# Windowed attention on one core: negated maxima in sixteen rows, wide shift matmuls, and the normalising moved from VectorE to GpSimd

## The chip, the cores and the metric

The kernel runs on one core of a Trainium2 chip. The metric is the time of one execution on the device in microseconds (us), as the median of several runs. The core has five engines that run their own instruction streams and meet only at semaphores: TensorE (PE; its weight loads are shown as PEld), VectorE (DVE), ScalarE (ACT), GpSimd (POOL) and SyncE (SP), which issues the DMAs here.

## The reference

The input is x with 8 batches of 512 tokens of 128 numbers. It is normalised over the last axis, and the result goes into two branches. One is attention with 16 heads of 8 numbers and a window of 64 keys (each query sees itself and the 63 tokens before it). The other is an FFN with a router, 16 experts of width 64 and a shared expert. The output is x + s * silu(ffn).

```python
xn = layernorm(x)
q, k, v = heads(xn @ Wq.T), heads(xn @ Wk.T), heads(xn @ Wv.T)
scores = einsum('bhsd,bhswd->bhsw', q, window(k)) / 8 ** 0.5   # -inf where there is no key
s = einsum('bhsw,bhswd->bhsd', softmax(scores), window(v)).reshape(8, 512, 128) @ Wo.T
c = top4_of_two_best_groups(sigmoid(xn @ gate_kernel) + gate_bias)  # normalised, times 2.5
y = sum_e c[:, e] * (silu(xn @ w_gate[e]) * (xn @ w_up[e])) @ w_down[e]
g = silu(y + (silu(xn @ sw_gate) * (xn @ sw_up)) @ sw_down)
out = x + s * g
```

## The kernel before, in words

**First stage.** The kernel first computes the whole FFN, in 72 chunks (8 batches with 9 chunks each). For a chunk PE makes gate and up products, ACT applies SiLU, DVE multiplies (`hidden`), ACT casts the high part (L651), and POOL subtracts to get the low part (`low_part`, L502); PE then multiplies by the down weights, three chunks later. Between the chunks DVE computes the routing in pieces, the projections of q, k and v are made and written to scratch in DRAM, and POOL builds constants for the second stage. One constant is `head_row`. It is a set of 0/1 matrices, each of which picks one row of a small table and spreads it over 128 output rows. `rows_of_halves` builds it in four pieces, each one memset (L443) and two selects (L446), in the chunks 18, 20, 22 and 24 (`pass2_constants`).

**Second stage.** The attention runs over 64 blocks of 64 queries, in a software pipeline with one step per block. The 16 heads of a block are handled in two halves with 8 heads each. A half fills one PSUM bank with scores: 128 keys on the partitions, 8 heads x 64 queries on the columns. In the step of block j the engines do the following:

- PE: `scores(j)`, then `values(j-3)` (probabilities times v), then `shift(j-1)`, then one of the two parts of the output projection (`project_out` or `tokens_back`), `rows_transpose(j-4)`, and `max_transpose(j)`.
- DVE: `row_max` for both halves of j (a reduction with 32x32 transposes, L967), `denominator(j-3)` (L991), `value_sum(j-3)` (L995), `minus_max(j)` (L974), `normalise(j-3)` (L1002), `max_high(j)` (L980), `gated` or `residual` (L1010 or L1015), and `max_low(j)` (L984).
- ACT: two exponentials (L680), two small copies of the transposed output (L697), and two casts of the probabilities to f16 (L687).
- POOL: the low parts of the probabilities of both halves (L538).

**The maxima.** Softmax needs the maximum over the keys, which lie on the partitions. `row_max` gives for each 32-partition group and query a partial maximum, in 32 columns (16 heads x two halves of 32 queries). `max_transpose` turns them into `ps_mx`: 32 rows by 128 columns. `minus_max` reduces four groups of 32 columns and negates, into `nm_f`, 32 rows x 32 columns, in PSUM. `max_high` casts this to bf16, `max_low` puts what the cast lost into rows 32 and up of the same tile `nm`. `shift` then adds the negated maxima to the scores in PSUM: for each row one matmul with a matrix of `head_row` as weights and the 32 columns of `nm` as the moving side, 16 for a half.

**Order.** The order on each engine is written out by hand. Each engine waits at semaphores: `max_high` waits for `minus_max` of the same step, `minus_max` for `max_transpose`, which waits for `row_max`; `shift` waits for `max_low`; the exponentials wait for `shift`; `scores` of a later block waits for the exponentials that free its bank. The batches 1 to 7 are one hardware loop of eight steps on PE, DVE and ACT; batch 0 is written out ahead of it. On POOL the low parts are a loop over two blocks at a time. `denominator` waits until the normalising before has read the reciprocals, and `rows_transpose` waits for `normalise`.

Of the kernel before, what the change touches and what calls it, by code (L numbers as in the profile page):

```python
# [17 lines left out]
P = 128  # L18
BATCH, SEQ, D = 8, 512, 128
HEADS, HD, WINDOW = 16, 8, 64  # L20
# [16 lines left out]
BLK = WINDOW  # L37
BLOCKS = SEQ // BLK
HALVES = 2
HB = BLOCKS * HALVES  # L40
POS = HEADS // HALVES
HALF_ROWS = 2 * HEADS
PAIRS = POS // 2
PARTS = 3
VC = PARTS * HD + 1
# [12 lines left out]
LO_ROW = 32  # L58
SBANKS = 4
PBUFS = 4  # L60
# [6 lines left out]
def build(nc, x, wq, wk, wv, wo, gate_k, gate_b, w_gate, w_up, w_down, sw_gate, sw_up, sw_down, out):  # L67
    f32, f32r = mybir.dt.float32, mybir.dt.float32r
    bf16, f16 = mybir.dt.bfloat16, mybir.dt.float16
    ALU, ACT, AX = mybir.AluOpType, mybir.ActivationFunctionType, mybir.AxisListType  # L70
# [5 lines left out]
    with ctx:  # L76
        def sb(name, shape, dt):
            return ctx.enter_context(nc.sbuf_tensor(name, shape, dt))

        def sem(name):  # L80
            return ctx.enter_context(nc.semaphore(name))

        def wait(eng, s, v):

            if isinstance(v, int) and v <= 0:
                return
            eng.wait_ge(s, v)
# [17 lines left out]
        ident = sb("ident", [P, P], f32)  # L105
# [4 lines left out]
        mask_t = sb("mask_t", [P, 2 * BLK], bf16)  # L110
        mask_first = sb("mask_first", [P, 2 * BLK], bf16)
        ident_q = sb("ident_q", [P, POS, BLK], bf16)
        head_row = sb("head_row", [P, HALF_ROWS, P], bf16)
        expert_row = sb("expert_row", [2 * CPART + EXPERTS, ROUTED, P], bf16)
        expert_at = sb("expert_at", [2 * CPART + EXPERTS, EXPERTS], bf16)
        tri_g = sb("tri_g", [P, GROUPS, GROUPS], f32)
# [45 lines left out]

        v_win = [sb(f"v_win{u}", [P, 2, UNIT_BLOCKS // 2, HEADS * VC], bf16) for u in range(2)]
        mx = [sb(f"mx{p}", [P, HALF_ROWS], f32) for p in range(2)]
        nm = [sb(f"nm{p}", [P, BLK // 2], bf16) for p in range(2)]

        prob = sil + hid[0:2]
        p_hi, p_lo = ([work[:, at + p * SEQ // 2:at + (p + 1) * SEQ // 2].bitcast(f16) for p in range(PBUFS)]
                      for at in (4 * SEQ, 6 * SEQ))
        o_t, z_t = (work[:, n * SEQ:(n + 1) * SEQ] for n in range(2))  # L170
        y_out = work[:, 2 * SEQ:3 * SEQ].rearrange("p (t d) -> p t d", d=D)
        o_sum = sb("o_sum", [P, HEADS, HD], f32)
        o_norm = [sb(f"o_norm{p}", [P, D], f32) for p in range(2)]

        bank = [ctx.enter_context(nc.psum_tensor(f"bank{n}", [P, SEQ], f32)) for n in range(8)]
# [3 lines left out]
        FIRST_BANKS, FIRST_LOGITS = [ps_m, ps_g[0], ps_g[1], ps_u[1]], ps_c[0]  # L179

        ps_s, ps_pv, ps_o, ps_mx = bank[0:SBANKS], bank[4:6], bank[6], bank[7]
        o_rec = [ps[:, HEADS * VC:HEADS * VC + HEADS] for ps in ps_pv]
        nm_f = ps_mx[0:HALF_ROWS, 2 * P:2 * P + BLK // 2]


        x_in = [sem(f"x_in{b}") for b in range(BATCH)]
# [23 lines left out]
        score_ok, mx_ok, mxt_ok, nmf_ok, nmhi_ok, nm_ok, shift_ok = (sem(n) for n in  # L210
            ("score_ok", "mx_ok", "mxt_ok", "nmf_ok", "nmhi_ok", "nm_ok", "shift_ok"))
        prob_ok, phi_ok, plo_ok, pv_ok = sem("prob_ok"), sem("phi_ok"), sem("plo_ok"), sem("pv_ok")
        osum_ok, orec_ok, onorm_ok, ot_ok, otc_ok = (sem(n) for n in ("osum_ok", "orec_ok", "onorm_ok", "ot_ok", "otc_ok"))
# [180 lines left out]
        def _(pool):  # L394
            steps = [0]

            def then(ins):
# [11 lines left out]
                                         pattern=[[1, GROUPS], [-1, GROUPS]], channel_multiplier=0))  # L409
# [5 lines left out]
            for n in range(PARTS):  # L415
                rows = expert_at[n * CPART:n * CPART + EXPERTS, :]
                last = nc.gpsimd.affine_select(out=rows, in_=rows, compare_op=ALU.not_equal, fill=1.0, base=0,
                                               pattern=[[-1, EXPERTS]], channel_multiplier=1)
# [20 lines left out]
            PIECES = 4  # L439

            def rows_of_halves(n):
                cols = slice(n * HALF_ROWS // PIECES, (n + 1) * HALF_ROWS // PIECES)
                then(nc.gpsimd.memset(head_row[:, cols, :].rearrange("r h k -> r (h k)").bitcast(f32), 0.0))  # L443
                for lead in (0, LO_ROW):
                    rows = head_row[lead:lead + HALF_ROWS, cols, :]
                    then(nc.gpsimd.affine_select(out=rows, in_=rows, compare_op=ALU.not_equal, fill=1.0, base=-cols.start,  # L446
                                                 pattern=[[-1, HALF_ROWS // PIECES], [0, P]], channel_multiplier=1))

            def window_masks():
                then(nc.gpsimd.memset(mask_t[:, :], 0.0))  # L450
# [84 lines left out]
            def half_block(n, k):  # L535
                pool.wait_ge(phi_ok, n + 1)
                wait(pool, pv_ok, n - PBUFS + 1)
                nc.gpsimd.tensor_tensor(p_lo[k], prob[k][:, :], p_hi[k], ALU.subtract).then_inc(plo_ok, 1)  # L538
            for k in range(PBUFS):
                half_block(k, k)  # L540
            with pool.Fori(1, BATCH * HB // PBUFS) as i:
                for k in range(PBUFS):
                    half_block(i * PBUFS + k, k)


        @block.scalar
# [164 lines left out]
        def _(dve):  # L711
# [259 lines left out]
            def minus_max(j):  # L971
                wait(dve, nm_ok, j)
                dve.wait_ge(mxt_ok, j + 1)
                nc.vector.tensor_reduce(nm_f[:, :], ps_mx[0:HALF_ROWS, 0:P].rearrange("h (c q) -> h q c", c=4),  # L974
                                        AX.X, ALU.max, negate=True).then_inc(nmf_ok, 1)

            def max_high(j, k):
                dve.wait_ge(nmf_ok, j + 1)
                wait(dve, shift_ok, HALVES * (j - 1))
                nc.vector.tensor_copy(nm[k % 2][0:HALF_ROWS, :], nm_f[:, :]).then_inc(nmhi_ok, 1)  # L980

            def max_low(j, k):
                dve.wait_ge(nmhi_ok, j + 1)
                nc.vector.tensor_tensor(nm[k % 2][LO_ROW:LO_ROW + HALF_ROWS, :], nm_f[:, :], nm[k % 2][0:HALF_ROWS, :],  # L984
                                        ALU.subtract).then_inc(nm_ok, 1)

            def denominator(j, p):
                wait(dve, onorm_ok, j)
                dve.wait_ge(pv_ok, HALVES * (j + 1))
                o = ps_pv[p][:, 0:HEADS * VC].rearrange("p (h c) -> p h c", c=VC)  # L990
                nc.vector.reciprocal(o_rec[p], o[:, :, VC - 1]).then_inc(orec_ok, 1)  # L991

            def value_sum(j, p):
                o = ps_pv[p][:, 0:HEADS * VC].rearrange("p (h c) -> p h c", c=VC)
                nc.vector.tensor_reduce(o_sum[:, :, :], o[:, :, 0:PARTS * HD].rearrange("p h (n d) -> p h d n", n=PARTS),  # L995
                                        AX.X, ALU.add).then_inc(osum_ok, 1)

            def normalise(j, p):
                dve.wait_ge(osum_ok, j + 1)
                dve.wait_ge(orec_ok, j + 1)  # L1000
                wait(dve, ot_ok, j - 1)
                nc.vector.tensor_tensor(o_norm[p][:, :].rearrange("p (h a d) -> p a h d", h=2, d=HD),  # L1002
                                        o_sum[:, :, :].rearrange("p (a h) d -> p a h d", h=2),
                                        o_rec[p].rearrange("p (a h) -> p a h", h=2).unsqueeze(3).to_broadcast([P, HEADS // 2, 2, HD]),
                                        ALU.mult).then_inc(onorm_ok, 1)

            def gated(b, t):
                cols = slice(t * P, (t + 1) * P)
# [9 lines left out]
            def step(b, k, first=False, tail=False):  # L1018

                j = b * BLOCKS + k  # L1020
                rows = not (first and k < PV_LAG) and not (tail and k >= PV_LAG)
                m, p = j - PV_LAG, (k - PV_LAG) % 2
                if not tail:
                    for h in range(HALVES):
                        row_max(j, k, h)
                if rows:
                    denominator(m, p)
                    value_sum(m, p)
                if not tail:
                    minus_max(j)  # L1030
                if rows:
                    normalise(m, p)
                if not tail:
                    max_high(j, k)
                if not (first and k < OUT_LAG) and not (tail and k >= OUT_LAG):
                    out_b, t = b if k >= OUT_LAG else b - 1, (k - OUT_LAG) % BLOCKS // 2
                    if k % 2 == 0:
                        gated(out_b, t)
                    else:
                        residual(out_b, t)  # L1040
                if not tail:
                    max_low(j, k)
# [10 lines left out]
        def _(pe):  # L1053
            mm = nc.tensor.matmul
# [169 lines left out]
            def max_transpose(j, k):  # L1224
                pe.wait_ge(mx_ok, HALVES * (j + 1))
                wait(pe, nmf_ok, j)
                nc.tensor.transpose(ps_mx[0:HALF_ROWS, 0:P], mx[k % 2][:, :], ident[:, :]).then_inc(mxt_ok, 1)

            def shift(j, k):
                pe.wait_ge(nm_ok, j + 1)  # L1230
                for h in range(HALVES):
                    for row in range(2 * POS):
                        cols = slice(row * BLK // 2, (row + 1) * BLK // 2)
                        last = mm(ps_s[(k * HALVES + h) % SBANKS][:, cols], head_row[:, h * 2 * POS + row, :], nm[k % 2][:, :],  # L1234
                                  start=False, stop=True, skip_group_check=True)
                    last.then_inc(shift_ok, 1)

# [99 lines left out]
```

## Time and profile before

| what | value |
|---|---|
| runs | 449.38, 450.7, 451.44 us; median 450.7 |
| profiled execution | 449.67 us, of which 448.0 us are the span from the first to the last instruction |
| mean granted TensorE clock | 0.97 |
| busy: PE, DVE, ACT, POOL | 93%, 78%, 66%, 69% of the span |
| instructions: PE, DVE, ACT, POOL | 5567, 929, 622, 286 |

Shares of busy time are means over stages. The first stage takes up to about 250 us, the attention the rest. The busy time of PE includes the time in which a matmul only waits for its pipeline to empty, so matmuls overlap in the records. In a timeline the bracket at the end of a row says how long the engine was idle before it and what ended that.

### The profile page before, as it was taken

Reading aid. Unit: us, or ns where it says so; the run is one execution under the profiler, and the core shown is the slowest. Engines: PE = TensorE matmul, PEld = TensorE weight load, DVE = VectorE, ACT = ScalarE, POOL = GpSimd, SP = SyncE. Lnnn points to the kernel's source line nnn. Section 1 sums busy time; section 2 is a strip of 40 time slices with the busy share of each in tenths; the row PEclk is TensorE's granted clock in tenths of the full one; section 3 lists DMA queues with packets and bytes.
Section 4 is the critical chain, followed back from the end, with each engine's and each line's share of the span. In section 5 each row is a group of like instructions: output and inputs, shape, how many; then the busy total and the mean of one; then the engine's idle time right before and its main releaser. Section 6 shows DMA issues by size and latency. Waiting matters only on the chain.

```text
span 448.0 us, 15687 instructions
## 1 busy us (share of the span) xinstructions
PE 416.5 (93%) x5567; PEld 330.6 (74%) x5567; DVE 347.2 (78%) x929; ACT 294.2 (66%) x622; POOL 309.3 (69%) x286
## 2 busy tenths in 40 slices
PE   6999899997894999999999989799999999999996
PEld 5987677775663777777777677588787878787873
DVE  6587766579897465656656689789999999999993
ACT  3442556543533666666575588688888888888883
POOL 3205978796943688757676678668787887878783
PEclk9679999999996999999999999989999999999999
DMA  8830212110001356556995266548483838383600
GB/s 197 208 74 0 72 52 79 47 45 0 0 1 51 99 151 184 163 159 195 214 272 164 45 120 113 106 104 151 93 156 86 161 79 166 78 172 76 122 12 26
DMA packets 57313, 48.09 MB, mean 107 GB/s; under 512 B 14400, under 2 KB 53696, under 8 KB 55744
## 3 DMA queue, kind: packets, MB, share of 16 engines
q1 hardware_dynamic: 57280, 47.68, 45.8%
q8 instruction: 18, 0.29, 0.3%
q14 instruction: 15, 0.12, 0.1%
HBM read 24.85 MB, written 22.81 MB: 106 GB/s over the span
## 4 chain that ended last, share of the span: by engine, by line
PE 47%; DVE 33%; issue 12%; POOL 4%; DVEq 2%; ACT 1%; DMA 1%; POOLq 0%; ACTq 0%
PE bank L1058 11%; PE bank L1060 11%; PE bank L1059 11%; DVE mx L967 10%; DVE o_sum L995 3%; PE bank L1077 2%; PE bank L1157 2%; PE bank L1234 2%; DVE o_norm L1002 2%; DVE nm L984 2%; DVE bank L991 2%; POOL h_lo L502 2%; PE bank L1218 2%; DVE bank L974 2%; DVE sil L923 1%
## 5 line engine op out<-in xcount | busy, mean ns | idle before, releaser
L502 POOL TENSOR_TENSOR h_lo<-hid,h_hi 128x512 fp32r<-128x512 f32 x72 | 93.8, 1307 | 70.8 <-ACT h_hi L651 48.0
L538 POOL TENSOR_TENSOR work<-sil,work 128x512 f16<-128x512 f32 x64 | 72.9, 1160 | 23.3 <-PE bank L1253 12.2
L538 POOL TENSOR_TENSOR work<-hid,work 128x512 f16<-128x512 f32 x64 | 72.8, 1159 | 21.7 <-PE bank L1253 17.5
L967 DVE TRANSPOSE_TENSOR_REDUCE mx<-bank 128x16 f32<-128x512 f32 x128 | 84.1, 695 | 4.7 <-PE bank L1220 1.8
L923 DVE TENSOR_TENSOR sil<-sil,bank 128x512 f32<-128x512 f32 x64 | 43.9, 685 | 44.2 <-PE bank L1060 34.3
L646 ACT ACTIVATE sil<-bank 128x512 f32<-128x512 f32 x72 | 43.0, 598 | 41.8 <-PE bank L1060 41.2
L1234 PE MATMUL bank<-nm,head_row 128*128 128x32 bf16 x2048 | 62.1, 177 | 4.2 <-issue 4.1
L1234 PEld LDWEIGHTS bank<-nm,head_row 128*128 128x128 bf16 x2048 | 55.9, 96 | 6.1 <-issue 4.3
L651 ACT CAST h_hi<-hid 128x512 fp32r<-128x512 f32 x72 | 44.2, 614 | 23.8 <-DVE hid L926 23.0
L926 DVE TENSOR_TENSOR hid<-sil,bank 128x512 f32<-128x512 f32 x64 | 44.0, 687 | 4.0 <-PE bank L1157 1.8
L1218 PE MATMUL bank<-ident_q,mask_t 128*128 128x512 bf16 x112 | 43.0, 384 | 0.6 <-ACT sil L680 0.4
L680 ACT ACTIVATE hid<-bank 128x512 f32<-128x512 f32 x64 | 34.7, 595 | 13.1 <-PE bank L1234 13.0
L680 ACT ACTIVATE sil<-bank 128x512 f32<-128x512 f32 x64 | 34.8, 595 | 12.4 <-PE bank L1234 12.3
L1058 PE MATMUL bank<-h_hi,dn_hi 128*128 128x512 f32 x72 | 36.2, 503 | 2.2 <-POOL h_lo L502 2.1
L1252 PE MATMUL bank<-v_win,work 128*128 128x50 bf16 x512 | 35.4, 185 | 1.8 <-POOL work L538 1.2
L687 ACT CAST work<-hid 128x512 f16<-128x512 f32 x64 | 36.5, 617 | 0.8
L687 ACT CAST work<-sil 128x512 f16<-128x512 f32 x64 | 36.4, 617 | 0.8
L1253 PE MATMUL bank<-v_win,work 128*128 128x50 bf16 x512 | 35.1, 184 | 0.0
L1252 PEld LDWEIGHTS bank<-v_win,work 128*128 128x128 f16 x512 | 29.7, 96 | 3.1 <-ACT work L697 2.3
L995 DVE TENSOR_REDUCE o_sum<-bank 128x128 f32<-128x384 f32 x64 | 31.7, 495 | 0.0
L1253 PEld LDWEIGHTS bank<-v_win,work 128*128 128x128 f16 x512 | 29.6, 96 | 0.0
L697 ACT COPY work<-bank 64x64 f32<-64x64 f32 x128 | 26.0, 203 | 4.2 <-PE bank L1258 3.5
(213 smaller groups left out, 1085.8 us busy)
## 6 DMA issues: line engine op xcount, KB each, us to landing
v_win<-v_scr SPq DMA_DIRECT2D x16, 400.0 KB, 3.2
q_stack<-q_scr SPq DMA_DIRECT2D x16, 384.0 KB, 7.4
k_stack<-k_scr SPq DMA_DIRECT2D x8, 480.0 KB, 5.7
shared<-k_scr SPq DMA_DIRECT2D x8, 480.0 KB, 5.7
v_scr<-v_tok SPq DMA_DIRECT2D x8, 400.0 KB, 2.5
q_scr<-qk_part SPq DMA_DIRECT2D x16, 192.0 KB, 2.4
x_all<-in_L_attn_x SPq DMA_DIRECT2D x8, 256.0 KB, 3.5
q_scr<-qk_part SPq DMA_DIRECT2D x16, 128.0 KB, 2.3
```

What stands on the lines that cost most here:

```text
L502: nc.gpsimd.tensor_tensor(h_lo[h][:, :], hid[h][:, :], h_hi[h][:, :].bitcast(f32), ALU.subtract).then_inc(hlo_ok, 1)
L538: nc.gpsimd.tensor_tensor(p_lo[k], prob[k][:, :], p_hi[k], ALU.subtract).then_inc(plo_ok, 1)
L680: nc.scalar.activation(prob[at][:, :], ps_s[at][:, :], ACT.Exp).then_inc(prob_ok, 1)
L687: nc.scalar.copy(p_hi[at], prob[at][:, :]).then_inc(phi_ok, 1)
L967: nc.vector.tensor_reduce(mx[k % 2][:, h * 2 * POS:(h + 1) * 2 * POS], ps_s[(k * HALVES + h) % SBANKS][:, :].rearrange("p (n q) -> p n q", ...
L1058: mm(dst, a_hi, b_hi, start=start, stop=False)
L1059: mm(dst, a_hi, b_lo, start=False, stop=False)
L1060: return mm(dst, a_lo, b_hi, start=False, stop=stop)
L1218: mm(dst[:, :], mask[:, :], ident_q[:, :, :].rearrange("r h q -> r (h q)"), start=True, stop=True)
L1234: last = mm(ps_s[(k * HALVES + h) % SBANKS][:, cols], head_row[:, h * 2 * POS + row, :], nm[k % 2][:, :], start=False, stop=True, skip_gro ...
L1252: mm(dst, p_hi[at][:, cols], v, start=True, stop=False)
L1253: last = mm(dst, p_lo[at][:, cols], v, start=False, stop=True)
```

## The change

Three things are changed.

- The table of negated maxima has 16 rows (one for a head) of 64 queries instead of 32 rows of 32. `max_transpose` makes two transposes of 16 columns each (every second column of `mx`), side by side in `ps_mx`; `minus_max`, `max_high` and `max_low` work on 16 partitions with twice the columns; `shift` makes 8 matmuls of 64 columns for a half instead of 16 of 32 columns.
- `head_row` has 16 matrices instead of 32, so each of the four pieces that POOL builds is half as large.
- `normalise` runs on POOL instead of DVE. There it stands ahead of the low parts of the block that comes two blocks later, and the last two stand behind the last low parts. `o_sum` and `o_rec` have two buffers now, and `o_rec` lies in SBUF instead of PSUM. `denominator` waits for the normalising two blocks before instead of one.

```diff
-        head_row = sb("head_row", [P, HALF_ROWS, P], bf16)
+        head_row = sb("head_row", [P, HEADS, P], bf16)
...
-        nm = [sb(f"nm{p}", [P, BLK // 2], bf16) for p in range(2)]
+        nm = [sb(f"nm{p}", [P, BLK], bf16) for p in range(2)]
...
-        o_sum = sb("o_sum", [P, HEADS, HD], f32)
+        o_sum = [sb(f"o_sum{p}", [P, HEADS, HD], f32) for p in range(2)]
+        o_rec = [sb(f"o_rec{p}", [P, HEADS], f32) for p in range(2)]
...
-        o_rec = [ps[:, HEADS * VC:HEADS * VC + HEADS] for ps in ps_pv]
-        nm_f = ps_mx[0:HALF_ROWS, 2 * P:2 * P + BLK // 2]
+        nm_f = ps_mx[0:HEADS, 2 * P:2 * P + BLK]
...
             def rows_of_halves(n):
-                cols = slice(n * HALF_ROWS // PIECES, (n + 1) * HALF_ROWS // PIECES)
+                cols = slice(n * HEADS // PIECES, (n + 1) * HEADS // PIECES)
...
-                    rows = head_row[lead:lead + HALF_ROWS, cols, :]
+                    rows = head_row[lead:lead + HEADS, cols, :]
...
-            for k in range(PBUFS):
-                half_block(k, k)
-            with pool.Fori(1, BATCH * HB // PBUFS) as i:
+            def normalise(j, p):
+                pool.wait_ge(osum_ok, j + 1)
+                pool.wait_ge(orec_ok, j + 1)
+                wait(pool, ot_ok, j - 1)
+                nc.gpsimd.tensor_tensor(o_norm[p][:, :].rearrange("p (h a d) -> p a h d", h=2, d=HD),
+                                        o_sum[p][:, :, :].rearrange("p (a h) d -> p a h d", h=2),
+                                        o_rec[p][:, :].rearrange("p (a h) -> p a h", h=2).unsqueeze(3).to_broadcast([P, HEADS // 2, 2, HD]),
+                                        ALU.mult).then_inc(onorm_ok, 1)
+
+            def two_blocks(i, first=False):
                 for k in range(PBUFS):
+                    if k % HALVES == 0 and not first:
+                        normalise((i - 1) * 2 + k // HALVES, k // HALVES)
                     half_block(i * PBUFS + k, k)
+            two_blocks(0, first=True)
+            two_blocks(1)
+            with pool.Fori(2, BATCH * HB // PBUFS) as i:
+                two_blocks(i)
+            for p in range(2):
+                normalise(BATCH * BLOCKS - 2 + p, p)
...
-                nc.vector.tensor_reduce(nm_f[:, :], ps_mx[0:HALF_ROWS, 0:P].rearrange("h (c q) -> h q c", c=4),
+                nc.vector.tensor_reduce(nm_f.rearrange("n (h q) -> n h q", h=2), ps_mx[0:HEADS, 0:2 * P].rearrange("n (h c q) -> n h q c", h=2, c=4),
                                         AX.X, ALU.max, negate=True).then_inc(nmf_ok, 1)
...
-                nc.vector.tensor_copy(nm[k % 2][0:HALF_ROWS, :], nm_f[:, :]).then_inc(nmhi_ok, 1)
+                nc.vector.tensor_copy(nm[k % 2][0:HEADS, :], nm_f).then_inc(nmhi_ok, 1)
...
-                nc.vector.tensor_tensor(nm[k % 2][LO_ROW:LO_ROW + HALF_ROWS, :], nm_f[:, :], nm[k % 2][0:HALF_ROWS, :],
+                nc.vector.tensor_tensor(nm[k % 2][LO_ROW:LO_ROW + HEADS, :], nm_f, nm[k % 2][0:HEADS, :],
                                         ALU.subtract).then_inc(nm_ok, 1)
...
-                wait(dve, onorm_ok, j)
+                wait(dve, onorm_ok, j - 1)
...
-                if rows:
-                    normalise(m, p)
...
-                nc.tensor.transpose(ps_mx[0:HALF_ROWS, 0:P], mx[k % 2][:, :], ident[:, :]).then_inc(mxt_ok, 1)
+                both = mx[k % 2][:, :].rearrange("p (n h) -> p h n", h=2)
+                for h in range(2):
+                    last = nc.tensor.transpose(ps_mx[0:HEADS, h * P:(h + 1) * P], both[:, h, :], ident[:, :])
+                last.then_inc(mxt_ok, 1)
...
-                    for row in range(2 * POS):
-                        cols = slice(row * BLK // 2, (row + 1) * BLK // 2)
-                        last = mm(ps_s[(k * HALVES + h) % SBANKS][:, cols], head_row[:, h * 2 * POS + row, :], nm[k % 2][:, :],
+                    for row in range(POS):
+                        cols = slice(row * BLK, (row + 1) * BLK)
+                        last = mm(ps_s[(k * HALVES + h) % SBANKS][:, cols], head_row[:, h * POS + row, :], nm[k % 2][:, :],
                                   start=False, stop=True, skip_group_check=True)
```

## Rows read from the trace of the kernel before

**Rows 1.** The page, part 1: busy time, share of the span, instructions.

```profile
PE 416.5 (93%) x5567; PEld 330.6 (74%) x5567; DVE 347.2 (78%) x929; ACT 294.2 (66%) x622; POOL 309.3 (69%) x286
```

**Rows 2.** Busy us of PE, PEld, DVE, ACT, POOL; PE's clock, DMA share, GB/s.

```profile
300.00:350.00 50.00, 48.38 (x1208) 39.91 (x1206) 48.43 (x158) 43.86 (x106) 39.39 (x35) 1.00 0.66 126
```

**Rows 3.** Timeline of an ordinary step: start us, duration us, engine, line, operation.

```profile
425.08 1.31 DVE L967 TRANSPOSE_TENSOR_REDUCE mx<-bank 128x16 f32<-128x512 f32 x2
...
425.11 0.96 PE L1234 MATMUL bank<-nm,head_row 128*128 128x32 bf16 x32
...
426.32 0.23 DVE L991 RECIPROCAL bank<-bank 128x16 f32<-128x16 f32 x1
...
426.45 0.28 PE L1227 MATMUL bank<-ident,mx 128*32 128x128 f32 x1
426.46 0.49 DVE L995 TENSOR_REDUCE o_sum<-bank 128x128 f32<-128x384 f32 x1
...
426.88 0.27 DVE L974 TENSOR_REDUCE bank<-bank 32x32 f32<-32x128 f32 x1
427.07 0.27 DVE L1002 TENSOR_TENSOR o_norm<-o_sum,bank 128x128 f32<-128x128 f32 x1
...
427.26 0.17 DVE L980 CAST nm<-bank 32x32 bf16<-32x32 f32 x1
427.38 0.29 DVE L1010 TENSOR_TENSOR work<-bank,g_t 128x128 f32<-128x128 f32 x1
427.71 0.18 DVE L984 TENSOR_TENSOR nm<-bank,nm 32x32 bf16<-32x32 f32 x1
427.92 1.31 DVE L967 TRANSPOSE_TENSOR_REDUCE mx<-bank 128x16 f32<-128x512 f32 x2
...
427.98 2.28 POOL L538 TENSOR_TENSOR work<-hid,work 128x512 f16<-128x512 f32 x2 [0.55 <-PE bank L1253]
```

**Rows 4.** Timeline of DVE at the attention's start, before any normalising.

```profile
252.81 0.29 DVE L974 TENSOR_REDUCE bank<-bank 32x32 f32<-32x128 f32 x1 [0.47 <-PE bank L1227]
253.13 0.18 DVE L980 CAST nm<-bank 32x32 bf16<-32x32 f32 x1
```

**Rows 5.** Timeline of PE: warm-up transposes, and score matmuls of one half.

```profile
4.74 1.25 PE L1072 MATMUL bank<-ident 128*128 128x128 f32 x10
...
432.89 0.40 PE L1220 MATMUL bank<-q_stack,shared 128*128 128x64 bf16 x8
```

**Rows 6.** DVE by line, 100 to 150 us: busy us, mean ns | idle before.

```profile
L828 DVE TENSOR_TENSOR q_stack<-q_stack 128x256 f32<-128x256 f32 x1 | 1.5, 1507 | 0.0
...
L797 DVE TENSOR_TENSOR q_stack<-q_stack 128x256 f32<-128x256 f32 x1 | 0.4, 424 | 0.0
...
L806 DVE TENSOR_REDUCE q_stack<-q_stack 128x64 f32<-128x256 f32 x1 | 0.4, 419 | 0.0
```

**Rows 7.** POOL by line, the whole span.

```profile
L495 POOL TENSOR_TENSOR x_norm<-x_norm,rstd 128x512 f32<-128x512 f32 x4 | 4.2, 1043 | 0.0
...
L428 POOL TENSOR_SCALAR std<-mv 128x4 f32<-128x4 f32 x4 | 0.9, 230 | 1.1 <-DVE mv L721 1.1
L459 POOL TENSOR_SCALAR_AFFINE_SELECT ident_q<-ident_q 128x512 bf16<-128x512 bf16 x1 | 0.7, 665 | 0.1
```

**Rows 8.** Chain of waits, 108 to 150 us: start us, us, what.

```profile
109.89 0.47 POOL head_row L443
...
110.50 1.09 POOL head_row L446
...
111.77 1.04 POOL head_row L446
```

**Rows 9.** Timeline of DVE: the two steps after a turn of the batch loop.

```profile
344.37 1.31 DVE L967 TRANSPOSE_TENSOR_REDUCE mx<-bank 128x16 f32<-128x512 f32 x2 [0.16 <-issue]
...
347.43 1.31 DVE L967 TRANSPOSE_TENSOR_REDUCE mx<-bank 128x16 f32<-128x512 f32 x2
```

**Rows 10.** Waits from 275 to 438 us: in total, times, longest; timeline of PE.

```profile
DVE bank L974 <- PE bank L1227: 3.5, 3, 2.4
```

```profile
289.20 0.76 PE L1234 MATMUL bank<-nm,head_row 128*128 128x32 bf16 x24 [2.68 <-issue]
```

More of the change, by code:

```diff
@@ L441, in rows_of_halves @@
             def rows_of_halves(n):
-                cols = slice(n * HALF_ROWS // PIECES, (n + 1) * HALF_ROWS // PIECES)
+                cols = slice(n * HEADS // PIECES, (n + 1) * HEADS // PIECES)
                 then(nc.gpsimd.memset(head_row[:, cols, :].rearrange("r h k -> r (h k)").bitcast(f32), 0.0))
                 for lead in (0, LO_ROW):
-                    rows = head_row[lead:lead + HALF_ROWS, cols, :]
+                    rows = head_row[lead:lead + HEADS, cols, :]
                     then(nc.gpsimd.affine_select(out=rows, in_=rows, compare_op=ALU.not_equal, fill=1.0, base=-cols.start,
-                                                 pattern=[[-1, HALF_ROWS // PIECES], [0, P]], channel_multiplier=1))
+                                                 pattern=[[-1, HEADS // PIECES], [0, P]], channel_multiplier=1))
             def window_masks():
@@ L979, in max_high @@
                 wait(dve, shift_ok, HALVES * (j - 1))
-                nc.vector.tensor_copy(nm[k % 2][0:HALF_ROWS, :], nm_f[:, :]).then_inc(nmhi_ok, 1)
+                nc.vector.tensor_copy(nm[k % 2][0:HEADS, :], nm_f).then_inc(nmhi_ok, 1)
             def max_low(j, k):
                 dve.wait_ge(nmhi_ok, j + 1)
-                nc.vector.tensor_tensor(nm[k % 2][LO_ROW:LO_ROW + HALF_ROWS, :], nm_f[:, :], nm[k % 2][0:HALF_ROWS, :],
+                nc.vector.tensor_tensor(nm[k % 2][LO_ROW:LO_ROW + HEADS, :], nm_f, nm[k % 2][0:HEADS, :],
                                         ALU.subtract).then_inc(nm_ok, 1)
             def denominator(j, p):
-                wait(dve, onorm_ok, j)
+                wait(dve, onorm_ok, j - 1)
                 dve.wait_ge(pv_ok, HALVES * (j + 1))
                 o = ps_pv[p][:, 0:HEADS * VC].rearrange("p (h c) -> p h c", c=VC)
-                nc.vector.reciprocal(o_rec[p], o[:, :, VC - 1]).then_inc(orec_ok, 1)
+                nc.vector.reciprocal(o_rec[p][:, :], o[:, :, VC - 1]).then_inc(orec_ok, 1)
             def value_sum(j, p):
                 o = ps_pv[p][:, 0:HEADS * VC].rearrange("p (h c) -> p h c", c=VC)
-                nc.vector.tensor_reduce(o_sum[:, :, :], o[:, :, 0:PARTS * HD].rearrange("p h (n d) -> p h d n", n=PARTS),
+                nc.vector.tensor_reduce(o_sum[p][:, :, :], o[:, :, 0:PARTS * HD].rearrange("p h (n d) -> p h d n", n=PARTS),
                                         AX.X, ALU.add).then_inc(osum_ok, 1)
[L998 to L1005, printed above, removed]
             def gated(b, t):
```

## The prediction

> **What bounds the kernel now.** I read the page's first line, then the stretches, then one step of the attention stage instruction by instruction, then the places where DVE and POOL wait. Over the whole span PE looks like the limit (93% busy, DVE 78%) [rows 1]. In the stretch from 300 to 350 us, inside attention, DVE is busy 48.43 of 50 us, PE 48.38, ACT 43.86, POOL 39.39 [rows 2]. PE's busy time holds overlapped matmuls and weight loads, so I went by starts. One step (one block of 64 queries) lasts 2.84 us, from the `row_max` pair at 425.08 to the next at 427.92, and the reader should see that DVE never pauses in it: each start lies before or 0.03 to 0.06 us after the end of the one ahead, and no row of DVE shows idle time [rows 3]. PE's transpose at 426.45 ends at 426.73, 0.15 us before `minus_max` starts. POOL idles 0.55 us before each pair of low parts [rows 3]. So DVE's own sequence sets the step, from start to start:
>
> row_max pair 1.24, denominator 0.14, value_sum 0.42, minus_max 0.19, normalise 0.19, max_high 0.12, gated 0.33, max_low 0.21; sum 2.84.
>
> Of the 64 blocks the first three run in a different order of waits (below); 61 steps are counted.
>
> **The change, part by part.**
>
> *DVE, what goes.* `normalise` lasts 0.27 us, but between the starts of its neighbours it takes only 0.19, because `max_high`, behind it, anyway has to wait until `minus_max` has ended. It filled that wait: `minus_max` to `max_high` is 427.26 - 426.88 = 0.38 us. At the start of the stage, where nothing stood between them, the same pair is 253.13 - 252.81 = 0.32 us apart, the reduction's 0.29 us and 0.03 more [rows 4]. Taking `normalise` out is therefore worth 0.06, not 0.27.
>
> *DVE, what grows.* `minus_max` goes from 32 partitions of 128 numbers to 16 partitions of 256, giving 64 each. The row of that size is the routing's reduction of 128x256 to 128x64, 0.419 us, against 0.27 to 0.29 for 128 columns on 32 partitions [rows 3, 4, 6]: so the price goes by columns, 0.419 - 0.29 = 0.13 more for 128 more (1.0 ns each). `max_high` and `max_low` go from 32 to 64 columns: 32 x 1.0 ns = 0.03 each. Per step: -0.06 + 0.13 + 0.03 + 0.03 = +0.13. The reciprocal now writes SBUF: at most a few hundredths less; I take 0.01. So +0.12, and 61 x 0.12 = **+7.3 us**. Bounds: +0.08 (the reduction at 0.38) to +0.16 (it also waits for the second transpose), +4.9 to +9.8.
>
> Here a rule speaks for another result. In these rows instructions without a wait between them start before the previous has ended: 0.19 us after a start of 0.27 us duration [rows 3]. The Trainium skill, VectorE: DVE Perf Modes, section "Rules for kernel authors", says that the drain after each DVE instruction comes anyway, so one should lower the number of instructions, not of semaphores. By that rule one instruction less saves its whole duration and the bare wait costs nothing; the trace does not bear it out. What it would give is the first rival.
>
> *PE.* The second transpose: ten in a row took 1.25 us, so (1.25 - 0.27)/9 = 0.11 each [rows 5]. It moves the end from 426.73 to 426.84, against `minus_max` at 426.88: just covered; if it is late by 0.03 that is within the bound above. The shift: 32 matmuls of 32 columns take 0.96 us [rows 3]; eight of 64 columns take 0.40 [rows 5], so sixteen take 0.40 + 8 x 0.03 = 0.64. PE gains 0.32 and loses 0.11 a step. In an ordinary step this is worth nothing: PE then waits for `row_max` longer. If this cover went (DVE shorter), it would be PE's 0.2 us. Where PE is late it counts: after each turn of the loop over batches a step takes 347.43 - 344.37 = 3.06 us, PE being late [rows 9]; of the 0.22 beyond 2.84 I take back 0.18, in 7 turns: **-1.3 us** (0 to -1.5).
>
> *POOL.* `normalise` there: a broadcast product of 512 columns takes 1.043 us, a tensor_scalar of 4 columns 0.230 [rows 7]; per column 1.6 ns, so 0.23 + 124 x 0.0016 = 0.43. Bounds 0.26 (a quarter of 1.043) and 1.04. I take 0.43. It stands ahead of the low parts of the block two later, needs `value_sum` of the same DVE step (ended 426.95), and POOL is free at 427.43: no new wait. 0.43 lies in the 0.55 us of idle time, and low parts have 0.1 us more with the longer step. Behind POOL's two new waits stand `p_lo`, then PE's `values`; they move only if normalise passes some 0.6. `rows_transpose` wants o_norm only after the next shift, about 1 us later. In the tail the last two normalisings queue behind the last low parts: **+0.25 us** (0 to 0.5).
>
> *Constants in the first stage.* `head_row` is built by POOL in four pieces, between the low parts of the FFN, each of a memset and two selects; the chain of waits runs through the whole of the fourth, 109.89 to 112.81 = 2.92 us [rows 8]. Halved, a select of 512 columns is 0.67 instead of about 1.1 [rows 7, 8], the memset 0.3: about 1.0 less for each piece. For the fourth that is -1.0. The other three lie under DVE's routing, whose products of two SBUF operands take 1.51 us when POOL works and 0.42 when it doesn't [rows 6]; three microseconds less POOL work at half that effect gives -1.5. **-2.5 us** (0, if later PE work absorbs it, to -4.5).
>
> *Instruction gaps.* In the first pass of the loop PE stands 2.68 us in the middle of a shift with nothing to wait for, and `minus_max` waits for the transpose three times, 3.5 us in all [rows 10]. The changed PE program has 15 matmuls and weight loads fewer in a step; whether that shortens such gaps no row shows. Between 0 and -3.5; I take **-0.5**, near the end at which nothing changes.
>
> Sum: 7.3 - 1.3 + 0.25 - 2.5 - 0.5 = +3.2 us. The profiled execution took 449.67 (span 448.0 and 1.67 around it), 1.0 below the median 450.7. Carried to the median: 453.9.
>
> **The rivals.**
>
> 1. *Faster: DVE gets shorter.* If DVE's step went by the durations, normalise would save 0.27 and the widening cost 0.19: -0.07 x 61 = -4.3, and with the other terms -8.3: 442.4. For it: DVE is the bound and loses an instruction. Against: the overlapping starts [rows 3]. It decides only if the step grows by less than 4.05/61 = 0.07.
>
> 2. *Level: the give-backs are larger.* Step +0.09 (5.5), boundaries -1.3, first stage -3, gaps -1.5, tail 0.25: about 0, 450.7. For it: the contention in [rows 6] is large, PE's gaps are in the shift itself. Against: each needs its far half.
>
> 3. *Much slower: POOL becomes the bound.* Low parts take 2.28 us [rows 3]; with normalise over about 0.6 POOL passes the new step of 2.96. At 0.8, with 0.1 of waits, the step is 3.18: +0.22 x 61 = +13.4 more, 467; at 1.04 about 482. For it: strided output, an inner run of 8, and two waits on POOL, which no row shows together. Against: 0.43 by columns. The Trainium skill, GPSIMD Engine Reference, section "Engine selection", puts elementwise work on VectorE, with GpSimd some two times slower for two inputs; taken on the 0.27 us this is an estimated 0.54, at the brim of the idle time, and no run here shows it yet.
>
> **How the numbers follow.** Forecast (DVE stays the bound, +0.09 to +0.16 a step, small give-backs): 0.55, its own range 451.5 to 458. Rival 1: 0.10. Rival 2: 0.25. Rival 3: 0.10. About 0.5% (2.25 us) is what a measurement of this kernel tells from no change. Slower by more: 0.45 of the forecast's 0.55 and rival 3, 0.55. Within: 0.10 of the forecast and 0.21 of rival 2, 0.31. Faster: rival 1 and 0.04 of rival 2, 0.14. Range 445 to 461: it leaves out most of rivals 1 and 3.
>
> **What would show it.** In the profile after: `minus_max` 0.40 to 0.42 us, `max_high` starting 0.44 to 0.46 after it instead of 0.38, the row_max period near 2.96 in ordinary steps; DVE without waits on PE beyond 0.05; POOL's normalise near 0.43 and the low parts starting as long after the cast as now; head_row pieces near 2 us; the attention stage starting 2 to 3 us earlier. Wrong if the period is 2.8 or less (then the overlap was misread), if POOL shows no idle time, or if attention starts as late as before.

## The result and the profile after

The changed kernel takes 453.57 us in the median of 9 runs (452.04 to 454.49), the kernel before 450.7 us in 9 runs on the same chip. The ratio is 1.0065, with a 95% interval of 1.0041 to 1.0089: slower by 0.65%, 2.9 us. The forecast was 453.9 us. The profiled execution of the changed kernel took 453.57 us and its span is 451.8 us, 3.8 us more than before.

The sum came out, but two of its terms did not: the step of the attention grew by more than forecast, and waits in the first sixteen blocks vanished, which the forecast nearly kept. The following rows show both. First the page's line of busy times of the changed kernel, to be held against [rows 1].

```profile
PE 402.4 (89%) x4543; PEld 314.5 (70%) x4607; DVE 352.2 (78%) x865; ACT 294.0 (65%) x622; POOL 329.8 (73%) x350
```

Then the busy times of the stretch that answers to [rows 2], in the same order of engines, behind them the granted clock, the DMA share and GB/s.

```profile
300.00:350.00 50.00, 42.37 (x875) 33.48 (x891) 47.94 (x130) 40.81 (x98) 43.72 (x50) 1.00 0.58 115
```

PE has 960 weight loads fewer, 15 for each of 64 steps (its matmul records are 1024 fewer, as 64 records of other matmuls are missing), and is busy 42.37 us of 50 where it was busy 48.38. DVE has 64 instructions fewer and is as full as before, 47.94 of 50. An engine that did not set the step has been relieved. Next an ordinary step in the timeline of the changed kernel, to be held against [rows 3]. The lines have moved: `row_max` is L982, `denominator` L1006, `value_sum` L1010, `minus_max` L989, `max_high` L995, `residual` L1021, `max_low` L999, and `normalise` on POOL is L543.

```profile
425.40 1.31 DVE L982 TRANSPOSE_TENSOR_REDUCE mx<-bank 128x16 f32<-128x512 f32 x2
...
425.42 0.64 PE L1241 MATMUL bank<-nm,head_row 128*128 128x64 bf16 x16
...
426.63 0.22 DVE L1006 RECIPROCAL o_rec<-bank 128x16 f32<-128x16 f32 x1
...
426.77 0.39 PE L1233 MATMUL bank<-ident,mx 128*16 128x128 f32 x2 [0.45 <-DVE mx L982]
426.78 0.49 DVE L1010 TENSOR_REDUCE o_sum<-bank 128x128 f32<-128x384 f32 x1
...
427.20 0.42 DVE L989 TENSOR_REDUCE bank<-bank 16x64 f32<-16x256 f32 x1
...
427.43 0.41 POOL L543 TENSOR_TENSOR o_norm<-o_sum,o_rec 128x128 f32<-128x128 f32 x1
...
427.65 0.21 DVE L995 CAST nm<-bank 16x64 bf16<-16x64 f32 x1
...
427.85 0.29 DVE L1021 TENSOR_TENSOR work<-bank,x_all 128x128 f32<-128x128 f32 x1
...
428.13 2.27 POOL L538 TENSOR_TENSOR work<-sil,work 128x512 f16<-128x512 f32 x2 [0.29 <-ACT work L702]
...
428.17 0.21 DVE L999 TENSOR_TENSOR nm<-bank,nm 16x64 bf16<-16x64 f32 x1
...
428.42 1.31 DVE L982 TRANSPOSE_TENSOR_REDUCE mx<-bank 128x16 f32<-128x512 f32 x2
```

The step is 428.42 - 425.40 = 3.02 us, where it was 2.84 [rows 3]. From start to start: row_max 1.23, denominator 0.15, value_sum 0.42, minus_max 0.45, max_high 0.20, residual 0.32, max_low 0.25. The transposes and the shift cost what the rows before gave: 0.39 and 0.64 us. PE now waits 0.45 us for `row_max`; `normalise` takes 0.41 us on POOL, and the low parts behind it still find POOL idle, 0.29 us until ACT releases them (0.55 us until PE did before [rows 3]).

To see where the 3.8 us of the two spans lie, three starts of `row_max` are enough: of block 0, of block 16 (behind the loop's first pass) and of block 63. First the kernel before, then the changed one, both in the timeline of DVE.

```profile
248.59 1.31 DVE L967 TRANSPOSE_TENSOR_REDUCE mx<-bank 128x16 f32<-128x512 f32 x2 [1.84 <-PE bank L1220]
...
298.31 1.31 DVE L967 TRANSPOSE_TENSOR_REDUCE mx<-bank 128x16 f32<-128x512 f32 x2 [0.19 <-issue]
...
433.59 1.31 DVE L967 TRANSPOSE_TENSOR_REDUCE mx<-bank 128x16 f32<-128x512 f32 x2
```

```profile
246.31 1.31 DVE L982 TRANSPOSE_TENSOR_REDUCE mx<-bank 128x16 f32<-128x512 f32 x2 [1.84 <-PE bank L1224]
...
293.70 1.31 DVE L982 TRANSPOSE_TENSOR_REDUCE mx<-bank 128x16 f32<-128x512 f32 x2
...
437.50 1.31 DVE L982 TRANSPOSE_TENSOR_REDUCE mx<-bank 128x16 f32<-128x512 f32 x2
```

Attention starts 2.28 us earlier. Blocks 0 to 16 take 47.39 us instead of 49.72. Blocks 16 to 63 take 143.80 instead of 135.28, 3.060 a step instead of 2.878 (turns of the batch loop included). The rest is 14.3 instead of 14.4. With 0.181 (8.52 / 47) more for each of the first 16 steps too (2.9 us), something in these blocks gave back 2.33 + 2.9 = 5.2 us. The waits say what is gone: from 275 to 441 us `minus_max` does not wait for the transposes at all, where it waited three times [rows 10]. The answer for 250 to 440 us has two such waits left, both while the pipeline fills, ahead of 254 us:

```profile
DVE bank L989 <- PE bank L1233: 1.1, 2, 0.6
```

No PE gap of the kind in [rows 10] is left inside a shift. In the first stage the fourth piece of `head_row` takes 107.60 to 109.66 = 2.06 us where it took 2.99 in the same view (2.92 in the chain [rows 8]); the other three take 1.86 to 1.87, where they took 2.98 to 2.99.

```profile
107.60 0.31 POOL L443 MEMSET head_row<- 128x256 f32 x1
108.06 1.60 POOL L446 TENSOR_SCALAR_AFFINE_SELECT head_row<-head_row 16x512 bf16<-16x512 bf16 x2
```

### The profile page after: what moved, and what is told of

Read it like the earlier page. It is cut to its first block and busy times, and to the rows that moved or that the text cites. A ratio compares the mean times of both kernels' runs of the same rounds, so it can differ in the third digit from the quotient of the medians.

```text
span 451.8 us, 13786 instructions
## 1 busy us (share of the span) xinstructions
PE 402.4 (89%) x4543; PEld 314.5 (70%) x4607; DVE 352.2 (78%) x865; ACT 294.0 (65%) x622; POOL 329.8 (73%) x350
## 5 line engine op out<-in xcount | busy, mean ns | idle before, releaser
L982 DVE TRANSPOSE_TENSOR_REDUCE mx<-bank 128x16 f32<-128x512 f32 x128 | 84.1, 695 | 4.3 <-PE bank L1224 1.8
L1233 PE MATMUL bank<-ident,mx 128*16 128x128 f32 x128 | 25.1, 278 | 23.4 <-DVE mx L982 23.1
L1241 PE MATMUL bank<-nm,head_row 128*128 128x64 bf16 x1024 | 40.8, 193 | 1.6 <-DVE nm L999 0.7
L1241 PEld LDWEIGHTS bank<-nm,head_row 128*128 128x128 bf16 x1024 | 33.6, 98 | 7.1 <-DVE nm L999 2.4
L1259 PE MATMUL bank<-v_win,work 128*128 128x50 bf16 x512 | 34.9, 185 | 1.7 <-POOL work L538 1.5
L1260 PE MATMUL bank<-v_win,work 128*128 128x50 bf16 x512 | 34.6, 183 | 0.0
L1233 PEld LDWEIGHTS bank<-ident,mx 128*16 128x16 f32 x128 | 7.2, 98 | 38.3 <-DVE mx L982 38.3
L1010 DVE TENSOR_REDUCE o_sum<-bank 128x128 f32<-128x384 f32 x64 | 31.6, 494 | 0.0
```

What stands on the lines that cost most here:

```text
L982: nc.vector.tensor_reduce(mx[k % 2][:, h * 2 * POS:(h + 1) * 2 * POS], ps_s[(k * HALVES + h) % SBANKS][:, :].rearrange("p (n q) -> p n q", ...
L1259: mm(dst, p_hi[at][:, cols], v, start=True, stop=False)
L1260: last = mm(dst, p_lo[at][:, cols], v, start=False, stop=True)
```

## The experiments

The same three starts are given for every kernel, from the profiled executions. The column "first pass" is the time from block 0 to 16 less 16 times the step, so it holds the waits of the pipeline's filling, of batch 0 and of the loop's first pass; only differences between its rows mean something. The five kernels that build the halved `head_row` once start block 0 at 246.10 to 247.00 us and the four that build the whole one at 248.59 to 249.57, so one such start is good to about 1 us.

| kernel | median us | ratio to before (95%) | block 0 at | step, blocks 16 to 63 | first pass |
|---|---|---|---|---|---|
| before | 450.7 | 1 | 248.59 | 2.878 | +3.7 |
| changed | 453.57 | 1.0065 (1.0041 to 1.0089) | 246.31 | 3.060 | -1.6 |
| e1, normalise on POOL alone | 449.62 | 0.9963 (0.9946 to 0.998) | 249.57 | 2.880 | +4.0 |
| e2, sixteen rows alone | 454.42 | 1.0074 (1.0053 to 1.0095) | 246.46 | 3.066 | -1.2 |
| e3, changed, gated between | 442.05 | 0.9803 (0.9773 to 0.9832) | 246.10 | 2.859 | +0.1 |
| e4, changed, shift split | 455.32 | 1.0117 (1.0081 to 1.0153) | 246.35 | 3.062 | -0.8 |
| e5, e1 with gated between | 442.09 | 0.9798 (0.9764 to 0.9833) | 248.76 | 2.727 | +5.8 |
| e6, e3 with shift split | 448.06 | 0.9931 (0.9905 to 0.9957) | 247.00 | 2.860 | +4.9 |
| e7, before, gated first | 448.73 | 0.9959 (0.9933 to 0.9985) | 248.84 | 2.834 | +4.2 |
| e9, changed, pieces twice | 457.12 | 1.0136 (1.0105 to 1.0168) | 249.71 | 3.060 | -1.6 |

The theory was that of the prediction: DVE's starts, not its durations, set the step. Its rivals were that durations count, and that PE's waits in the first pass went for a reason other than its shorter program.

**e1: only normalise moves to GpSimd.** The edit is made in the kernel before; the maxima stay in 32 rows.

```diff
-                if rows:
-                    normalise(m, p)
...
+                    if k % HALVES == 0 and not first:
+                        normalise((i - 1) * 2 + k // HALVES, k // HALVES)
```

> Only the move of normalise to GpSimd; the maxima keep 32 rows of 32. Theory (starts count, not durations): minus_max to max_high 0.32 us instead of 0.38, the DVE sequence 2.78 instead of 2.84 a step, so -0.06 x 61 = -3.7 us, unless GpSimd (2.27 + 0.41 + waits) holds the step at 2.8 to 2.85; the long gap of TensorE in the loop's first pass stays, since its program is that of before: 446 to 450 us. Rival (durations count): DVE 0.27 less a step, the step at GpSimd's limit near 2.75: 444. If the gaps in the changed kernel went away because normalise left DVE, they are gone here too: 443.

The time is 0.2% to 0.5% below before, within what was called no change. It lies in the range of the theory, but not for the theory's reason: the step is 2.880 where it was 2.878, not 0.06 less. The move of `normalise` gave the step nothing, and where the 1.1 us of the median come from is not shown (the profiled execution, 451.07 us, is the slowest of the eleven). The timeline of e1 shows what became of the 0.06.

```profile
402.43 0.27 DVE L989 TENSOR_REDUCE bank<-bank 32x32 f32<-32x128 f32 x1
402.74 0.18 DVE L995 CAST nm<-bank 32x32 bf16<-32x32 f32 x1
...
402.93 0.29 DVE L1021 TENSOR_TENSOR work<-bank,x_all 128x128 f32<-128x128 f32 x1
403.25 0.18 DVE L999 TENSOR_TENSOR nm<-bank,nm 32x32 bf16<-32x32 f32 x1
...
403.46 1.32 DVE L982 TRANSPOSE_TENSOR_REDUCE mx<-bank 128x16 f32<-128x512 f32 x2
```

`max_high` starts 0.31 us after `minus_max`, as expected, 0.07 earlier than with `normalise` between. But the instruction behind it starts 0.19 us later instead of 0.12 [rows 3]: after a bare wait `max_high` no longer overlaps with its successor. Both together are zero. The rival of the durations fell with it: `normalise` was busy for 0.27 us a step, and taking it away gave none of that. GpSimd as the limit was not reached either: e5, below, runs a step of 2.73 with `normalise` there.

**e2: only the sixteen rows and the wide shift.** Made in the kernel before; `normalise` stays on DVE.

```diff
-                nc.tensor.transpose(ps_mx[0:HALF_ROWS, 0:P], mx[k % 2][:, :], ident[:, :]).then_inc(mxt_ok, 1)
+                    last = nc.tensor.transpose(ps_mx[0:HEADS, h * P:(h + 1) * P], both[:, h, :], ident[:, :])
...
-                    for row in range(2 * POS):
+                    for row in range(POS):
```

> Only the sixteen rows with wide shifts; normalise stays on DVE. Theory: normalise now fills the wait of max_high, minus_max to max_high 0.53 instead of 0.45, step 3.06 to 3.11 instead of 3.03, TensorE's gaps gone as in the changed kernel, attention starting as early as there: 455 to 458 us. Rival (durations count): 0.27 more a step than the changed kernel, 3.30, 470. If the gaps went because of the move to GpSimd, they return here: 459 to 463.

The step is 3.066, as in the changed kernel, and the first pass is as short as there. So the whole lengthening, +0.188, is the widening, and the gaps went with the sixteen rows and the wide shift, not with the move. In the timeline of e2:

```profile
403.54 0.42 DVE L974 TENSOR_REDUCE bank<-bank 16x64 f32<-16x256 f32 x1
...
403.88 0.27 DVE L1002 TENSOR_TENSOR o_norm<-o_sum,bank 128x128 f32<-128x128 f32 x1
404.08 0.20 DVE L980 CAST nm<-bank 16x64 bf16<-16x64 f32 x1
404.21 0.27 DVE L1015 TENSOR_TENSOR work<-bank,x_all 128x128 f32<-128x128 f32 x1
...
404.51 0.21 DVE L984 TENSOR_TENSOR nm<-bank,nm 16x64 bf16<-16x64 f32 x1
...
404.76 1.31 DVE L967 TRANSPOSE_TENSOR_REDUCE mx<-bank 128x16 f32<-128x512 f32 x2
```

`minus_max` takes 0.34 up to the next start instead of 0.19 (+0.15), `max_low` 0.25 instead of 0.21 (+0.04), `max_high` 0.13 instead of 0.12. `normalise`, back in its place, costs nothing here either: its 0.20 stand in the wait.

**e3: the wait filled with gated or residual.** Made in the changed kernel.

```diff
-                if not tail:
-                    max_high(j, k)
                 if not (first and k < OUT_LAG) and not (tail and k >= OUT_LAG):
...
                         residual(out_b, t)
+                if not tail:
+                    max_high(j, k)
                 if not tail:
                     max_low(j, k)
```

> The changed kernel with gated or residual ahead of max_high on DVE, in the wait that normalise filled before. Theory: minus_max, gated, max_high, max_low take 0.33 + 0.20 + 0.24 + 0.25 = 1.02 instead of 0.45 + 0.20 + 0.32 + 0.25 = 1.22, the step 2.83 instead of 3.03: -12 us, 441.5, or 443 to 445 if GpSimd or ScalarE hold it near 2.9. Rival (the wait is not what costs; DVE is limited by what it streams): no change, 453.6.

The step falls by 0.20 to 2.859 (2.82 in ordinary steps), the time to 442.05: 8.7 us below before, 11.5 below the changed kernel, with the same instructions on every engine. In the timeline of e3:

```profile
402.38 0.42 DVE L989 TENSOR_REDUCE bank<-bank 16x64 f32<-16x256 f32 x1
...
402.72 0.27 DVE L1016 TENSOR_TENSOR work<-bank,g_t 128x128 f32<-128x128 f32 x1
...
402.92 0.20 DVE L995 CAST nm<-bank 16x64 bf16<-16x64 f32 x1
403.15 0.21 DVE L999 TENSOR_TENSOR nm<-bank,nm 16x64 bf16<-16x64 f32 x1
403.36 2.27 POOL L538 TENSOR_TENSOR work<-hid,work 128x512 f16<-128x512 f32 x2 [0.18 <-ACT work L702]
403.39 1.31 DVE L982 TRANSPOSE_TENSOR_REDUCE mx<-bank 128x16 f32<-128x512 f32 x2
```

`gated` starts 0.34 us after `minus_max` and takes 0.20; `max_high` finds its input ready. `max_low` follows `max_high` after 0.23 instead of standing 0.32 behind `gated`. So a reduction of 0.42 us, whose result the next instruction needs, costs 0.34 with something independent behind it and 0.45 without. The filled wait is half of the gain: against the changed kernel `minus_max` takes 0.11 less up to the next start, and `gated` 0.12 less because `max_low` no longer stands behind it (`max_high` 0.03 more). POOL's idle time is down to 0.18.

**e4: as many matmuls as before.** Made in the changed kernel.

```diff
-                    for row in range(POS):
-                        cols = slice(row * BLK, (row + 1) * BLK)
+                    for row in range(2 * POS):
+                        cols = slice(row * BLK // 2, (row + 1) * BLK // 2)
+                        part = slice(row % 2 * BLK // 2, (row % 2 + 1) * BLK // 2)
...
-head_row[:, h * POS + row, :], nm[k % 2][:, :],
+head_row[:, h * POS + row // 2, :], nm[k % 2][:, part],
```

> The changed kernel with each shift matmul of 64 columns cut into two of 32 with the same weights, so that TensorE has as many matmuls as before, and DVE and GpSimd are as in the changed kernel. Theory (the gaps of TensorE in the loop's first pass come with the number of its instructions): the gaps are back, 3 to 5 us, 457 to 458.5; ordinary steps stay 3.03. Rival (the gaps hang on the two-way timing of DVE, or are chance): as the changed kernel, 453.6. If TensorE's 0.32 us a step were of use, ordinary steps get longer: 0.3 x 61 = 18 us more.

Inconclusive by itself. Ordinary steps are the same, so PE's 0.32 us a step were indeed worth nothing. In the profiled execution only 0.8 of the 5.2 us are back (one gap of 0.91 us on PE); the six runs lie between 453.2 and 458.2 us, two of them at the 458 of the theory.

**e5: gated between, with 32 rows.** The edit is that of e3, made in e1.

> Normalise on GpSimd, maxima in 32 rows of 32 as before, and gated or residual ahead of max_high. Theory (DVE's starts set the step until another engine does): DVE's sequence is 1.24 + 0.14 + 0.42 + 0.19 + 0.20 + 0.22 + 0.21 = 2.62, so GpSimd (2.27 + 0.41 + some 0.1 of waits) and ScalarE (2.64 + waits) take over at 2.75 to 2.80: -0.06 x 61 = -3 to -5 us against before, with TensorE's gaps in the first pass: 445 to 448. Rival (DVE alone counts): 2.62, 437. Rival (the widening is what costs nothing): equal to the kernel with sixteen rows and gated between, 442.

The step is 2.727, below the expected 2.75 to 2.80, and the time 442.09 is lower than the theory's 445 to 448: better than expected, for the step and for no other part (the gaps are there, +5.8). The last rival's time of 442 came, but not its mechanism, as the widening does cost: the step is 0.13 shorter than that of e3. DVE's own sequence would be 2.62; POOL is now fuller than DVE and ACT, 48.31 us of 50:

```profile
300.00:350.00 50.00, 49.48 (x1272) 41.84 (x1271) 47.38 (x150) 46.13 (x112) 48.31 (x56) 1.00 0.69 134
```

Two starts of `normalise` on POOL, 401.88 and 404.59, are 2.71 us apart with 0.41 + 2.28 = 2.69 us of work between them, so POOL sets this step; the expected 0.1 us of waits did not come.

```profile
401.88 0.41 POOL L543 TENSOR_TENSOR o_norm<-o_sum,o_rec 128x128 f32<-128x128 f32 x1
...
402.35 2.28 POOL L538 TENSOR_TENSOR work<-sil,work 128x512 f16<-128x512 f32 x2
...
404.59 0.41 POOL L543 TENSOR_TENSOR o_norm<-o_sum,o_rec 128x128 f32<-128x128 f32 x1
```

So the two costs are now visible apart. Against e3, 32 rows save 0.132 a step, 8.3 us in 63 steps (POOL takes the rest of DVE's 0.2), and lose 2.7 us at the start and 5.8 in the first pass. Hence the equal times.

**e6: the fast order with as many matmuls as before.** The edit is that of e4, made in e3.

> Sixteen rows, normalise on GpSimd, gated between, and each shift matmul cut into two of 32 columns, so that TensorE has the instruction count of before and the step is about that of before. Theory (the gaps come when TensorE uses up its instructions faster than they arrive, so with their number for each microsecond): the gaps are back at 3 to 5 us, 445 to 447; ordinary steps 2.82 to 2.85. Rival (the gaps belong to the 32-row program for another reason, such as the transfers around it): 442.

The step stays at 2.860 and the first pass grows from +0.1 to +4.9; the time is 6.0 us above e3, more than the 3 to 5 expected (0.9 us of it lie ahead of block 0, within the spread of such starts). The waits of e6 from 250 to 440 us name the place, a PE gap in which no engine is waited for (here in `values`):

```profile
DVE o_rec L1006 <- PE bank L1261: 3.9, 2, 2.6
...
PE bank L1261 <- issue: 3.4, 1, 3.4
```

So the number of matmuls brings the gaps back, with sixteen rows and all, when the steps are as short as before; with the steps of the changed kernel, 0.2 us longer, they nearly stayed away (e4).

The traces also say what PE waits for. Among the DMA queues in part 3 of the page two carry instructions. On one of them, q8, the kernel before moves two packets more than the changed one:

```profile
q8 instruction: 18, 0.29, 0.3%
```

```profile
q8 instruction: 16, 0.26, 0.3%
```

The difference lies in the first sixteen blocks. From 250 to 300 us q8 moves 8 packets of 16 KB in each of the six kernels with narrow shift matmuls (before, e1, e4, e5, e6, e7) and 6 in each of the four others; from 300 to 430 us, when the loop repeats, it moves none in any. In all six the largest gap of PE in these blocks comes behind the same number of its weight loads since the kernel's start, 2076, whether the next instruction is one of `shift` or, in e4 and e6, one of `values`. And it ends a little over a microsecond after a packet of q8 has:

| kernel | PE idle, us | packet on q8, us | from packet's end to gap's end, us |
|---|---|---|---|
| before | 286.51 to 289.19 | 286.04 to 287.91 | 1.28 |
| e1 | 287.40 to 290.47 | 287.46 to 289.04 | 1.43 |
| e4 | 284.62 to 285.52 | 281.87 to 283.80 | 1.72 |
| e5 | 285.25 to 288.52 | 285.63 to 287.22 | 1.30 |
| e6 | 284.44 to 287.79 | 284.95 to 286.53 | 1.26 |
| e7 | 286.25 to 289.10 | 286.22 to 287.94 | 1.16 |

So PE has used up the instructions that were there and waits for the next packet of them. This is read from the counts and times, as no record ties a packet to an instruction.

**e7: the kernel before with gated ahead of minus_max.**

```diff
+                    if k % 2 == 0:
+                        gated(out_b, t)
+                    else:
+                        residual(out_b, t)
                 if not tail:
                     minus_max(j)
...
                 if not tail:
                     max_high(j, k)
...
-                    if k % 2 == 0:
-                        gated(out_b, t)
-                    else:
-                        residual(out_b, t)
                 if not tail:
                     max_low(j, k)
```

> The kernel before with nothing changed but the order on DVE: gated or residual ahead of minus_max, so that max_low follows max_high directly. Theory: gated takes 0.20 there, minus_max, normalise 0.19 each, max_high 0.21, max_low 0.21: 1.00 instead of 0.19 + 0.19 + 0.12 + 0.33 + 0.21 = 1.04; -0.04 x 61 = -2.4 us, 448. Rival (order changes nothing, since DVE does the same work): 450.7. Rival (gated now waits for the projection): slower, 452.

The step is 2.834, 0.044 less, the time 0.15% to 0.67% less: the order alone is worth what the starts say, about 2 us.

**e9: the pieces of head_row built twice.** Made in `rows_of_halves` of the changed kernel.

```diff
+                for _ in range(2):
                     then(nc.gpsimd.memset(...))
                     for lead in (0, LO_ROW):
...
```

> The changed kernel with each of the four pieces of head_row built twice, so that GpSimd spends 3.4 us on a piece instead of 1.7 and 2.9 before. Theory (the halved constants let attention start earlier): the second row_max of attention at 253.5 to 254.5 instead of 251.9, +1.6 to +2.5 us, 455.2 to 456. Rival (the first stage's gain came from elsewhere or is absorbed by TensorE): 453.6.

Attention starts 3.40 us later than in the changed kernel, the time is 3.6 us higher. Four more builds of about 1.86 us are 7.4 us of POOL, so the share that reaches the start is 3.4/7.4 = 0.46, more than the 0.24 to 0.37 that was expected (1.6 to 2.5 of four times 1.7). In the change itself the four pieces are 0.9 to 1.1 us shorter each, 4.3 us in all, and the start moved by 2.28, a share of 0.53. The two agree within the spread of the starts.

## Why the prediction was right, and where not

**The time and its sign.** Slower by 0.65% where 453.9 us were forecast: the likeliest case came, and the range held it. It came with two terms wrong by about 5 us each, in opposite directions, and both lie outside the bounds that the prediction gave them. That the time came within 0.4 us is luck, not the mechanism.

**The step: mis-sized at "taking normalise out is worth 0.06".** The prediction read correctly that `normalise` stood in a wait. It took the wait to end with `max_high`'s start. The runs show that the cost of the bare wait goes on for one more instruction: in e1 0.07 are won before `max_high` and 0.07 lost behind it, so the removal is worth 0.00. The widening was forecast at 0.19 and measured at 0.188 (e2), though in other parts: 0.15 for `minus_max`, 0.04 for `max_low`, next to nothing for `max_high`. The 0.01 for the reciprocal into SBUF rested on no row, and the runs show nothing of it (0.15 for `denominator` where it was 0.14). Over blocks 0 to 63 the step's growth is 0.181 x 63 = 11.4 us. Forecast were 7.3 - 1.3 = 6.0 with the turns of the loop: of the -1.3 little came, as PE's lateness still shows at each later turn (3.11 to 3.12 and 3.17 to 3.18 us for the step into block 24 and its like and the one behind it, where they were 2.97 to 2.99 and 3.00 to 3.06).

**Instruction gaps: -0.5 forecast, -5.2 measured.** The prediction took the value near "nothing changes" and bounded it at -3.5, since it counted only the waits of `minus_max` after 275 us [rows 10]; one of 1.30 us at 267 us went too. e2, e5 and e6 show that the narrow shift brings the gaps, and e4 that the length of the step matters too. The packets on q8 and the fixed place of the large gap in PE's program show that these are PE's instructions arriving late (e6). Why they come too late stays open: the packet of the gap before took 1.87 us and one at 290.92, with nothing else on the DMA engines, 0.96, so sharing them with other transfers accounts for 0.9 of the 2.68 us, and why the packet did not start earlier no record shows.

**First stage: -2.5 forecast, -2.28 measured.** The way it came, by about half the time that POOL saves, is what e9 supports.

**Tail: +0.25 forecast, -0.1 measured.** The last `normalise` stood idle for 0.92 us until `value_sum` was done, so it did not queue behind the low parts.

**POOL.** 0.41 us for `normalise` against 0.43 forecast, and one wait of PE for it, of 0.2 us in the tail. Rival 3 did not occur, and e5 shows how near it is: at a step of 2.73 POOL sets the pace. Of rival 2 the larger give-backs came, 7.6 us in all, but not its step, which grew by twice its 0.09.

**Rival 1, the rule on the number of instructions.** The Trainium skill, VectorE: DVE Perf Modes, section "Rules for kernel authors", advises to lower the number of DVE instructions and not to mind semaphores. Here one instruction less changed the step by 0.002 us (e1), and the same instructions in another order changed it by 0.20 (e3): in this kernel the measurement goes against the rule. Another section of the same page, "Two Vector instructions with no wait between them", fits the rows better: by its model an instruction whose output starts in another quadrant of 32 partitions than the last output into the same memory starts only when all earlier ones have finished. `max_low` writes from partition 32 and all others from 0, and the rows agree: `max_low` starts 0.33 after a `gated` of 0.29 [rows 3], and `row_max` after `max_low` has ended in every kernel here. In e7 it is `max_high`, shorter than `gated`, that it has to wait for (and whose result it needs in any case).

## What to carry to other kernels

Here an instruction that filled a dependent wait cost nothing, and taking it out brought nothing; look for the start of the second instruction behind it, not only of the first. On an engine that runs in order, price a step by the differences of starts, and before removing work try what else can stand in the wait: here one line moved was worth 11.5 us, four times what the whole change lost. Spare instructions on an engine that is not the limit can still count where a program runs for the first time: look at the packets of the instruction queues.

## What the runs showed of the hardware

- A DVE reduction of 256 columns on 16 partitions takes 0.42 us, one of 128 columns on 32 partitions 0.27: the same number of elements, priced by columns.
- DVE products of two SBUF operands took 0.42 us, and 1.51 us beside a low part on POOL [rows 6]; four builds more of 1.86 us on POOL delayed the stage behind them by 0.46 of their time (e9).
- PE stood for 0.90 to 3.35 us with no engine to wait for, in the first pass of its loop, in the programs with 32 narrow shift matmuls a step (before, e1, e4, e5, e6, e7), always behind the same number of its weight loads and 1.2 to 1.7 us after a packet on the instruction queue q8 had ended. In those with 16 no wait of this kind was longer than 0.4 us.
